# A transformer block on one core: another order of loads, splits and modulation products at the start

### Which function is being tuned?

```python
mod = silu(c) @ ada_w.T + ada_b
shift_msa, scale_msa, gate_msa, shift_mlp, scale_mlp, gate_mlp = split(mod, 6)
h = rmsnorm(x, g1, D) * (1 + scale_msa) + shift_msa
q, k, v = (h @ qkv_w.T + qkv_b)          # 3 x 16 heads x 36
q, k = rmsnorm(q, qg, 36) * 36 ** -0.5, rmsnorm(k, kg, 36)
o = softmax(q @ k.T) @ v
x = x + tanh(gate_msa) * (o @ proj_w.T + proj_b)
h2 = rmsnorm(x, g2, D) * (1 + scale_mlp) + shift_mlp
x = x + tanh(gate_mlp) * (gelu(h2 @ fc1_w.T + fc1_b) @ fc2_w.T + fc2_b)
```

### Which lines change?

The condition, x of batch 0, the gains and the QKV bias are loaded through ScalarE's queue. SyncE starts with four halves of modulation weights, then weight groups 0 to 3, with the later halves behind them. The first batch's QKV no longer waits for a group's whole split: each pass waits for its own part, and the last two tail copies have a semaphore of their own. Modulation product 2 moves from slot 0 to slot 3 of the first batch, 3 and 4 to slot 0 of the second, 5 to its slot 1. In the first batch VectorE's subtractions of groups 2 and 3 go into slots 1 and 2, behind the stacks, and ScalarE's copies behind the reads of the stacks. Ten matmuls on a zeroed tile, whose results nothing reads, stand at the start, and eight behind the first transposes of x.

```diff
+IDLE = (10, 8)
...
-            sp.dma_start(condt[:, 0:KF, :], cond_t[0:KF * P, :].rearrange("(k p) n -> p k n", p=P)
-                         ).then_inc(cond_in, 16)
-            sp.dma_start(condt[0:TAIL, KF, :], cond_t[KF * P:D, :]).then_inc(cond_in, 16)
-            load_ada(0, 1)
-            sp.dma_start(xin[:, :], x[0]).then_inc(x_in, 16)
-            load_ada(2)
-            for i, g in enumerate((g1, g2, qg, kg)):
-                sp.dma_start(gains[:, i:i + 1], g.partition_broadcast(P)).then_inc(gains_in, 16)
-            sp.dma_start(fc2_b_rows, fc2_b.partition_broadcast(B)).then_inc(fc2_b_in, 16)
-            sp.wait_ge(bias_zeroed, 2)
-            load_bias(0)
-            load_ada(3)
+            load_ada(0, 1, 2, 3)
             load_w(0)
+            load_w(1)
             sp.wait_ge(x_scaled, 1)
             sp.dma_start(xin[:, :], x[1]).then_inc(x_in, 16)
-            load_w(1)
-            load_ada(4, 5)
             load_w(2)
             load_w(3)
-            load_ada(6, 7)
+            load_ada(4, 5, 6)
             load_w(4)
-            load_ada(8, 9)
+            sp.wait_ge(bias_zeroed, 2)
             load_bias(1)
             load_w(5)
+            sp.dma_start(fc2_b_rows, fc2_b.partition_broadcast(B)).then_inc(fc2_b_in, 16)
+            sp.wait_ge(x_scaled, 2)
+            sp.dma_start(xin[:, :], x[2]).then_inc(x_in, 16)
+            load_ada(7, 8, 9, 10, 11)
...
+            def keep_busy(count):
+                for _ in range(count):
+                    nc.tensor.matmul(o_ps[:, :], qs[:, 0:T], qs[:, :], start=True, stop=True)
+            pe.wait_ge(idle_ready, 1)
+            keep_busy(IDLE[0])
...
             x_transposed(0)
+            keep_busy(IDLE[1])
...
+                    if early == 0 and n in (0, KF, 2 * KF):
+                        pe.wait_ge({0: w_hi_done, KF: w_split, 2 * KF: w_tails_done}[n], g + 1)
...
-                if early == 0:
-                    if g == 0:
-                        ada_part(2, y_ps)
-                    if g == 1:
-                        pe.wait_ge(tanh_done, 1)
-                        ada_part(3, y_ps)
-                    if g == 3:
-                        pe.wait_ge(h_made, 2 * KT)
-                        ada_part(4, y_ps)
+                if early == 0 and g == 3:
+                    pe.wait_ge(h_made, 2 * KT)
+                    ada_part(2, y_ps)
                 if early == 1 and g == 0:
+                    pe.wait_ge(tanh_done, 2)
+                    ada_part(4, y_ps)
+                if early == 1 and g == 1:
                     pe.wait_ge(coef_made, 3)
                     ada_part(5, y_ps)
...
-                    if early == 0:
-                        pe.wait_ge(w_split, g + 1)
                     slot(b, g, early, parity)
...
+            act.dma_start(condt[:, 0:KF, :], cond_t[0:KF * P, :].rearrange("(k p) n -> p k n", p=P)
+                          ).then_inc(cond_in, 16)
...
             h_hi_of(0, 0)
+            w_tails(0)
             w_hi(1)
...
+                if early == 0 and g != 2:
+                    w_hi((2, 3, None, 4)[g])
...
+                if early == 0 and g in (1, 2):
+                    w_lo(1 + g)
```

More of the change, by code:

```diff
@@ L288, in attention_stage @@
         w_hi_done = sem("w_hi_done")
+        w_tails_done = sem("w_tails_done")
         w_split = sem("w_split")
@@ L331, in attention_stage @@
         x1_done = sem("x1_done")
+        idle_ready = sem("idle_ready")
         steps = [(qkv_wt, g * GC, GC, (wq_raw, wq_x_raw, wq_y_raw), (wq_hi, wq_lo, wq_x, wq_y)) for g in range(G)]
@@ L418, in _ @@
             sp.wait_ge(gates_out, 48)
-            load_ada(10, 11)
             for n in range(EARLY):
@@ L425, in batch @@
                     x1_out_of(b - 2)
-                sp.wait_ge(x_scaled, b + 2)
+                if early >= 1:
+                    sp.wait_ge(x_scaled, b + 2)
                 if isinstance(b, int) and b + 2 >= B:
@@ L430, in batch @@
                     sp.dma_start(xin[:, :], x1_d[b + 2 - B]).then_inc(x_in, 16)
-                else:
+                elif early >= 1:
                     sp.dma_start(xin[:, :], x[bass.ds(b + 2, 1), :, :].rearrange("a t d -> (a t) d")
@@ L495, in x_transposed @@
                 elif isinstance(b, int) and b == 1:
-                    pe.wait_ge(tanh_done, 2)
+                    pe.wait_ge(coef_made, 2)
                 elif isinstance(b, int) and b == 2:
@@ L515, in _, with qkv @@
             passes += [(True, wq_x, KF)] + [(False, wq_hi, k) for k in range(KF)] + [(False, wq_y, KF)]
-            def qkv(g, parity, first, last_):
+            def qkv(g, parity, first, last_, early):
                 for n in range(first, last_):
                     hi, w, k = passes[n]
+                    if early == 0 and n in (0, KF, 2 * KF):
+                        pe.wait_ge({0: w_hi_done, KF: w_split, 2 * KF: w_tails_done}[n], g + 1)
                     a = h_hi[:, parity, :] if hi else h_lo
@@ L599, in slot @@
                         pe.wait_ge(v_left, u - 1)
-                    qkv(g, parity, 0, BEFORE_SCORES[g])
+                    qkv(g, parity, 0, BEFORE_SCORES[g], early)
                 if two:
                     scores(u)
-                if early == 1 and g < 2:
-                    coef_part(2 + g)
+                if early == 1 and g == 0:
+                    pe.wait_ge(tanh_done, 1)
+                    ada_part(3, y_ps)
+                if early == 1 and g in (1, 2):
+                    coef_part(1 + g)
                 if run:
-                    qkv(g, parity, BEFORE_SCORES[g], 9)
+                    qkv(g, parity, BEFORE_SCORES[g], 9, early)
                     if g == 0:
                         pe.wait_ge(h_split, b + 1)
-                    qkv(g, parity, 9, 14)
+                    qkv(g, parity, 9, 14, early)
                 if three:
@@ L637, in slot @@
                     pe.wait_ge(w_split, len(steps))
+                    pe.wait_ge(w_tails_done, len(steps))
                     pe.wait_ge(bias_split, 2)
@@ L663, in _ @@
         def _(act):
+            act.dma_start(condt[:, 0:KF, :], cond_t[0:KF * P, :].rearrange("(k p) n -> p k n", p=P)
+                          ).then_inc(cond_in, 16)
+            act.dma_start(condt[0:TAIL, KF, :], cond_t[KF * P:D, :]).then_inc(cond_in, 16)
             act.wait_ge(cond_in, 32)
@@ L667, in _ @@
             nc.scalar.activation(sigm[:, 0, :, :], condt[:, :, :], ACT.Exp, scale=-1.0).then_inc(silu_exp, 1)
+            act.dma_start(xin[:, :], x[0]).then_inc(x_in, 16)
+            for i, gain in enumerate((g1, g2, qg, kg)):
+                act.dma_start(gains[:, i:i + 1], gain.partition_broadcast(P)).then_inc(gains_in, 16)
+            act.wait_ge(bias_zeroed, 2)
+            for row in (64, 96):
+                act.dma_start(wq_y_raw[row:row + 1, :], qkv_b).then_inc(bias_in[0], 16)
             def w_hi(n):
@@ L678, in w_hi, with w_tails @@
                 nc.scalar.activation(hi[:, :, c], raw[:, :, c], ACT.Copy)
-                nc.scalar.activation(aside[64:128, (n % 2) * GC:(n % 2) * GC + cols], x_raw[64:128, c], ACT.Copy)
+                nc.scalar.activation(aside[64:128, (n % 2) * GC:(n % 2) * GC + cols], x_raw[64:128, c], ACT.Copy
+                                     ).then_inc(w_hi_done, 1)
+                if n >= 1:
+                    w_tails(n)
+            def w_tails(n):
+                _, c0, cols, (_, x_raw, y_raw), (_, _, x_, y_) = steps[n]
+                c = slice(c0, c0 + cols)
                 nc.scalar.activation(x_[0:64, c], x_raw[0:64, c], ACT.Copy)
-                nc.scalar.activation(y_[0:64, c], y_raw[0:64, c], ACT.Copy).then_inc(w_hi_done, 1)
+                nc.scalar.activation(y_[0:64, c], y_raw[0:64, c], ACT.Copy).then_inc(w_tails_done, 1)
             def bias_hi(i):
@@ L752, in slot @@
                 two = (early > 0 or g >= 2) and (run or g <= 1)
+                if early == 1 and g == 0:
+                    tanh_of(2, 0)
                 if two:
@@ L770, in slot @@
                                          ACT.Copy).then_inc(v_first, 1)
-                if early == 0 and g != 2:
-                    w_hi((2, 3, None, 4)[g])
                 if early == 1 and g == 0:
-                    w_hi(5)
-                    bias_hi(1)
+                    tanh_of(3, 1)
                 if two and g in PROBS_FIRST:
@@ L784, in slot @@
                     nc.scalar.activation(ks[0:ST, :], tk_ps[0:ST, :], ACT.Copy).then_inc(stack_read, 1)
+                if early == 0 and g != 2:
+                    w_hi((2, 3, None, 4)[g])
+                if early == 1 and g == 0:
+                    w_hi(5)
+                    bias_hi(1)
                 if two and g not in PROBS_FIRST:
@@ L788, in slot @@
                     square_x(b + 1)
-                if early == 0 and g < 2:
-                    tanh_of(2 + g, g)
                 if g == 2:
@@ L819, in _ @@
         def _(dve):
+            nc.vector.memset(qs[:, :].bitcast(F32), 0.0).then_inc(idle_ready, 1)
```

(15 more changed lines are left out.)

### What did one profiled run look like?

How to read it: one execution, slowest core, us unless ns; L and a number is a source line. 1 busy time by engine, 2 the same in 40 slices (tenths; PEclk the granted TensorE clock), 3 DMA queues, 4 the chain that set the end, 5 groups by cost and what they waited for, 6 DMA issues and landing times.

```text
span 1732.0 us, 35699 instructions
## 1 busy us (share of the span) xinstructions
PE 1687.3 (97%) x11672; PEld 1541.8 (89%) x11672; DVE 1142.0 (66%) x2722; ACT 957.4 (55%) x2165; POOL 504.5 (29%) x740
## 2 busy tenths in 40 slices
PE   6999999999999999998799999999999999999998
PEld 3799999999999999997798888888888999999998
DVE  4788888888888888887542334433246766666676
ACT  4777777777777777776664434434434333333332
POOL 1355555565555565554001112111000000000000
PEclk8999999999999999999899999999999999999999
DMA  9501111111011111012546767666456666666665
GB/s 265 151 29 55 39 43 54 54 54 54 34 48 54 54 54 52 30 55 76 180 160 212 241 234 245 226 236 227 161 181 211 210 217 201 213 215 210 200 218 178
DMA packets 111436, 243.95 MB, mean 141 GB/s; under 512 B 12160, under 2 KB 27276, under 8 KB 111376
## 3 DMA queue, kind: packets, MB, share of 16 engines
q1 hardware_dynamic: 111376, 243.17, 43.4%
HBM read 157.97 MB, written 85.16 MB: 140 GB/s over the span
## 4 chain that ended last, share of the span: by engine, by line
PE 49%; SPq 1%; DMA 1%; DVE 1%; ACT 1%; issue 0%; ACTq 0%; DVEq 0%
PE acc L1450 25%; PE acc L1516 22%; PE acc L1434 1%; SPq L119 0%; DMA gelu_sums<-g 0%; DMA w_lo_raw<-fc_w_dram 0%; PE acc L1475 0%; SPq L117 0%; ACT h L1542 0%; ACT g L1571 0%; DVE w_lo L1660 0%; DVE c L1770 0%; DVE w_lo_raw L1655 0%; SPq L1329 0%; DVE c L1689 0%
## 5 line engine op out<-in xcount | busy, mean ns | idle before, releaser
L1097 POOL TENSOR_TENSOR rpow<-ssg,minus_half 128x8 f32<-128x8 f32 x128 | 222.4, 1738 | 313.9 <-DVE ssg L1002 313.9
L1516 PE MATMUL acc<-w_hi,a_hi 128*128 128x288 f32 x987 | 293.4, 297 | 3.9 <-DVE a_lo L1682 3.8
L1516 PE MATMUL acc<-w_lo,a_hi 128*128 128x288 f32 x987 | 290.4, 294 | 0.0
L1516 PE MATMUL acc<-w_hi,a_lo 128*128 128x288 f32 x987 | 290.1, 294 | 0.0
L1582 ACT ACTIVATE a_hi<-a_lo_raw 128x896 fp32r<-128x896 f32 x144 | 137.0, 952 | 216.9 <-PE acc L1516 216.1
L1571 ACT ACTIVATE g<-acc,fc_b 128x512 f32<-128x512 f32 (+1 forms) x162 | 102.3, 638 | 235.9 <-PE acc L1450 230.9
L739 ACT ACTIVATE pr<-ts_ps,neg_max 128x128 f32<-128x128 f32 x512 | 145.4, 367 | 96.2 <-DVE neg_max L957 95.8
L1516 PEld LDWEIGHTS acc<-w_hi,a_hi 128*128 128x128 f32 x987 | 185.5, 188 | 7.6 <-issue 4.4
L1516 PEld LDWEIGHTS acc<-w_lo,a_hi 128*128 128x128 f32 x987 | 185.8, 188 | 0.0
L1516 PEld LDWEIGHTS acc<-w_hi,a_lo 128*128 128x128 f32 x987 | 185.7, 188 | 0.0
L1669 DVE TENSOR_TENSOR g<-g 128x256 f32<-128x256 f32 (+1 forms) x81 | 32.0, 394 | 225.4 <-ACT g L1571 225.4
(11 more groups left out here) (192 smaller groups left out, 3855.7 us busy)
## 6 DMA issues: line engine op xcount, KB each, us to landing
a_lo_raw<-gelu_sums SPq DMA_DIRECT2D x144, 384.0 KB, 3.2
gelu_sums<-g SPq DMA_DIRECT2D x63, 768.0 KB, 4.0
xin<-x_dram SPq DMA_DIRECT2D x32, 288.0 KB, 2.9
xres<-x_dram SPq DMA_DIRECT2D x32, 288.0 KB, 3.1
gate<-gate_msa_rows SPq DMA_DIRECT2D x32, 288.0 KB, 4.0
x_after_attention<-x SPq DMA_DIRECT2D x32, 288.0 KB, 2.1
row<-x_after_attention SPq DMA_DIRECT2D x32, 288.0 KB, 4.4
bias<-gated_fc_bias_rows SPq DMA_DIRECT2D x32, 288.0 KB, 4.6
```

The source lines that it names most:

```text
L1097: nc.gpsimd.tensor_tensor(rpow[:, :], ssg[:, :], minus_half[:, :], ALU.pow).then_inc(qk_pow, 1)
L1516: ins = nc.tensor.matmul(acc[:, bank, 0:NH], a[:, s, :], w[:, s, :], start=(k == 0 and j == 0), stop=(k == MP - 1 and j == 2))
```

### How fast was the old version?

| | |
|---|---|
| time, median of 3 runs | 1736.99 us (1731.67 to 1737.31) |
| profiled execution | 1733.88 us, span 1732.0 us |
| TensorE busy | 1687.3 us, 97% of the span |
| VectorE, ScalarE, GpSimd busy | 66%, 55%, 29% |
| TensorE idle for the first modulation weights | 7.1 us |
| TensorE idle for the first split weight group | 6.9 us |

### What was predicted before the run?

TensorE hardly waits from 33.5 us on, so idle time saved or added at the beginning changes the total. 5 us won less 1 to 2 us given back left 3.5 us: 1733.5 us, range 1727 to 1738.5 us.

### Did it help?

The edit cost 0.80% of the run time.

The changed kernel took 1750.24 us (median of 4 runs, 1749.29 to 1751.27) against 1736.8 us (4 runs); the ratio is 1.0080, interval 1.0060 to 1.0099. It is slower by about 13.4 us.

A forecast was written before the change was run, and what follows sets the result against it.

The forecast's parts named there:

- The step that failed: Second batch: moved modulation products fill small gaps on TensorE again; 1 to 2 us given back in all, first batch included.
- The gain: Start of the kernel, up to the first weight group's QKV on TensorE: 5 us together.
- the waits for each pass: First weight group's split: first pass needs only upper half and h, tails and subtraction come later; about 2 us.
- earlier loads: Kernel start: first group's transfer waits behind fewer issues, idle matmuls bring first modulation rows sooner; another 2 us.
- the clock: First group's matmuls after the wait at granted clock 0.50: eight idle matmuls bridge part of the wait; 1 us.
- The loss of the first batch: First two slots: without filler TensorE waits for the chain and the splits of groups 2 and 3; 1 to 2 us.
- The way to the other side: First four slots: splits delay the chain, clock falls in waits; some 10 us lost against 5, 1742 us; slower 0.10.

### Why was the prediction wrong?

The prediction said 1733.5 us, 3.5 us below the time before; the change made the kernel 13.4 us slower.

**The main cause.** The change put three modulation products into the second batch, where one had stood, and moved three steps of the engines that serve them: ScalarE's conversion of the last projection weights went behind its reads of the stacks, the tanh of the first gate behind another conversion, and VectorE's copying of the modulation rows behind the split of the probabilities. (The diff of the change above is abridged and shows none of these three moves.) TensorE has the transposes of those rows in the middle of a QKV and stood there for 5.15 us, and for 2.15 and 1.23 us at two other places. With these three orders put back, and the products left where the change has them, the kernel took 1736.7 us, a ratio of 1.0014 (0.9999 to 1.0029) in place of 1.0080. The conversion alone put back brought 1744.85 us (1.0054). What the other two orders cost each was not measured apart.

**The step that failed** is the sentence that in the second batch the products fill small gaps again, so that only 1 to 2 us are given back in all. It looked at the product's own time on TensorE only. Each product is read by other engines, and transposes that come soon after on TensorE wait for what they make of it. The second batch lost 11.4 us beside what its two additional products take. About 9.4 us of idle time stood there (2.15, 0.85, 5.15, 1.23) against 1.3 us before; nearly all of the rest was clock. Behind the 5.15 us the granted clock was 0.50 from 80 to 85 us, and the work from the transposes of the rows to the next product took 4.49 us, where it took 2.52 us with the orders put back.

**The gain came close to its size, in part by luck.** The prediction counted 5 us: 2 from the waits for each pass, 2 from earlier loads, 1 from the clock. In the changed kernel's profile 4.2 us had been won by the end of the first group's QKV: 1.78 us from the earlier start and 2.4 us from the clock (the group took 2.87 us where it had taken 5.31 us). The waits for each pass were sized well: from the start of ScalarE's conversion of the first weight group to the first QKV it took 4.4 us in all five kernels that have them, and 6.10 us before. The clock was chance: two more kernels have exactly this start, and in their profiles the first group's QKV took 5.18 us (the conversion alone put back) and 3.14 us (all three orders), and what had been won at its end was 0.6 us and 4.9 us. The earlier loads brought nothing that shows: the first weight group could be converted at 21.99 us, and at 23.29 and 21.08 us in these two, before at 22.09 us. The condition, alone at the head of one queue before, had to share with three modulation loads: ScalarE could read it at 6.55 us, before at 3.45 us, so the first product began 1.76 us later, and its twenty matmuls took 6.73 us, no less than the 6.31 us before. The Trainium skill, in "DMA: Bandwidth & Descriptors", section "Issuing engines are not separate DMA queues", says that loads started by different engines run on the same 16 DMA engines and interleave, and that a second issuer only saves time in issuing; the 3.1 us by which the condition came later agree with it. With the condition loaded first again the first product started at 6.70 us, and the first QKV still only at 27.32 us, as the weight group could be converted no earlier than at 22.90 us (1751.93 us, ratio 1.0090).

**The loss of the first batch was sized too small.** The prediction allowed 1 to 2 us for the slots that lost their filler; it was 6.4 us. Waits of 1.56 and 0.53 us for VectorE's subtractions of the second and third group and of 2.15 us for the stacks stand in the trace, where before there was one of 1.16 us, and behind them the granted clock was 0.74 and 0.57 from 35 to 45 us: the third group's QKV with its scores took 6.4 us (36.81 to 43.23 us), before 3.5 us (48.21 to 51.70 us). Before, two products stood in these slots. With the new start but the products and the splits in their old places, no wait for a split or a stack stands there; whether the missing products or the new order of the splits makes these waits was not tested apart. Even the kernel with the orders put back is no faster than the one before: in its profile, of the fastest of its ten runs, it has 4.9 us in hand behind the first group, and the first batch loses 6.0 us, more than all of it.

**The way to the other side** was named as splits that delay the first batch's chain with the clock falling in the waits, 10 us lost. The mechanism was right for the 6.4 us there; the larger part, 11.4 us, lay in the second batch, which the prediction thought safe.

**The start alone**, with the products in their old places, took 1738.33 us, a ratio of 1.0013 (0.9997 to 1.0029): whether it costs a little isn't settled, but it is not what cost 13 us. The order of the weight loads was the old one there; the kernel with the three orders put back, at 1.0014, has the new one too.

### What carries over to other kernels?

When a piece of TensorE's work is moved, follow its consumers on the other engines to the next point at which TensorE waits for them, and look for what else stands ahead of them in those engines' programs; a step that ran for nothing under a long product becomes a wait when it is put behind the product. Ahead of taking filler out of a pipeline that is still starting, count the latency that it covered: here the slots that lost two products of 5 us then lost 6.4 us to waits and to the clock. Work that is issued earlier is no gain as long as the transfer itself ends at the same time. And a lead of a few microseconds at the start of one profile is worth checking in a second one with the same start: here it was 4.2, 4.9 and 0.6 us.

### What did the runs show of the hardware?

- The eight idle matmuls did not hold the clock reliably. Of the five kernels that have them, only the changed one ran its whole first QKV at full clock: the idle matmuls took 2.09 us, and a wait of 1.58 us followed. With the condition loaded first they took 2.09 us and the wait was 2.30 us, with the conversion alone put back 2.07 us and 3.47 us, and both times the first four matmuls took 1.78 us, half clock. With the start alone the idle matmuls took 3.17 us, so some of them ran at half clock already, and behind a wait of 1.33 us the four took 1.78 us too. With all three orders put back they took 3.21 us, and with next to no wait (0.17 us) the four took 1.33 us.
- A short wait can be followed by half clock: in the second batch after, TensorE waited 1.23 us from 92.6 us, and the granted clock was 0.74 from 94 to 97 us and 0.69 from 97 to 100 us. Behind the 1.14 us in the kernel with the conversion put back it stayed at 1.00 from 75 to 85 us.
- The first weight group's landing hardly follows its issue. Issued at 12.45 us before, at 10.84 us with the condition loaded first and at 14.94 us with the start alone, it could be converted at 22.09, 22.90 and 23.34 us. In the three kernels with the loads of the change, issued at 13.56, 13.85 and 14.08 us, it could be converted at 23.29, 21.08 and 21.99 us.
- A small load can come later from a second queue. The condition (72 KB), issued within 2 us of the start each time, could be read at 3.45 and 3.55 us where it stood at the head of SyncE's queue, and between 5.92 and 6.55 us in the four kernels that load it through ScalarE's queue while SyncE's starts with modulation weights.
